# Column pieces ahead of strip pieces, the doubled identity added behind the row sums, and new load and operation orders in a graph layer with a layer norm

## The diff under test

Five things change. The four column pieces of tile 0 are loaded ahead of its strip pieces. The doubled identity is added by GpSimd after the sum of the rows instead of before it, and the degree takes the 2 as a constant; only the half of the tile that holds the diagonal waits for it. For tiles 0 and 1 a `fold` adds the first partial sums ahead of the last one. In the layer norm the root takes eps as its bias, straight from the variance. The lists of all engines get a new order; of most pairs, the first strip is loaded between the two halves of the block.

```diff
@@ sync @@
             load_col_piece(2)
             load_col_piece(3)
+            load_col_piece(0)
+            load_col_piece(1)
             load_strip_piece(0, 0)
             load_strip_piece(0, 1)
-            load_col_piece(0)
-            load_col_piece(1)
             load_strip_piece(0, 2)
             load_x(0)
             load_col(1)
+            load_strip_piece(1, 0)
             load_strip_piece(1, 1)
-            load_strip_piece(1, 0)
             load_x(1)
-            load_block(2, 0)
             load_block(2, 1)
             load_strip(2)
+            load_block(2, 0)
+            load_x(2)
+            load_strip(3)
+            load_block(4, 1)
             load_x(3)
-            load_strip(3)
-            load_x(2)
+            load_strip(4)
             load_block(4, 0)
-            load_block(4, 1)
-            load_strip(4)
             load_strip(5)
+            load_x(4)
             load_block(6, 1)
-            load_x(4)
+            load_strip(6)
             load_block(6, 0)
-            load_strip(6)
             load_x(5)
+            load_strip(7)
             load_x(6)
-            load_strip(7)
+            load_block(8, 1)
             load_x(7)
+            load_block(10, 0)
+            load_x(8)
+            load_strip(8)
             load_block(8, 0)
-            load_block(8, 1)
+            load_strip(10)
             load_block(10, 1)
-            load_strip(8)
-            load_x(8)
             load_strip(9)
+            load_x(10)
             load_x(9)
-            load_block(10, 0)
-            load_x(10)
-            load_strip(10)
...
@@ gpsimd @@
             def add_diagonal(t):
                 if t < NATURAL:
-                    pool.wait_ge(piece_in[t][-1], 16)
+                    pool.wait_ge(piece_done[t], 2)
                 else:
-                    pool.wait_ge(strip_in[t], 16)
+                    pool.wait_ge(sum_done, nth(SUM_ORDER, t))
...
@@ scalar, s_high @@
                     act.wait_ge(sum_done, nth(SUM_ORDER, t))
+                if half == t // HB:
+                    act.wait_ge(diag_done, nth(DIAG_ORDER, t))
...
@@ scalar, ln_root @@
                 act.wait_ge(var_ready, m + 1)
-                nc.scalar.activation(ln[:, m % 2, 1:2], ln[:, m % 2, 0:1], ACT.Sqrt).then_inc(lroot_done, 1)
+                act.wait_ge(eps_ready, 1)
+                nc.scalar.activation(ln[:, m % 2, 1:2], meanvar[:, m % 2, 1:2], ACT.Sqrt, bias=eps[:, 0:1]
+                                     ).then_inc(lroot_done, 1)
...
@@ vector @@
             def sum_rows(t):
                 dve.wait_ge(strip_in[t], 16)
-                dve.wait_ge(diag_done, nth(DIAG_ORDER, t))
                 dve.wait_ge(turned[t], 2)
...
+            def fold(t):
+                c = 4 * t
+                dve.wait_ge(piece_done[t], len(PIECES[t]) - 1)
+                if t == 0:
+                    nc.vector.tensor_scalar(partial[:, c + 3:c + 4], partial[:, c:c + 1], partial[:, c + 1:c + 2], 2.0,
+                                            ALU.add, ALU.add).then_inc(folded, 1)
...
             degree(5)
+            refine(4)
             prepare(5)
-            refine(4)
+            s_low(8)
+            z_low(4)
+            turn(7, 1)
+            refine(5)
             turn(6, 1)
-            z_low(4)
-            refine(5)
-            s_low(8)
-            turn(7, 1)
+            s_low(9)
+            turn(6, 0)
             turn(7, 0)
-            turn(6, 0)
-            s_low(9)
             sum_rows(6)
             z_low(5)
...
             add_part(2, 7)
-            turn(8, 1)
+            turn(8, 0)
+            turn(10, 0)
+            turn(11, 0)
+            turn(9, 0)
+            s_low(14)
             sum_rows(8)
-            s_low(14)
+            turn(10, 1)
             degree(8)
             prepare(8)
+            s_low(15)
             refine(8)
-            turn(9, 1)
-            z_low(8)
             sum_rows(9)
-            s_low(15)
-            turn(10, 0)
             s_low(16)
...
@@ tensor @@
                 transpose_batch(0, n)
-                busy(6 if n != CHUNK_ORDER[-1] else 30)
+                busy(2 if n != CHUNK_ORDER[-1] else 28)
```

More of the change, by code:

```diff
@@ L58, in gnn_resnorm_kernel @@
     EARLY_Z_END = 16
-    COPY_ORDER = [(0, 2), (0, 3), (0, 0), (0, 1), (1, 2), (1, 3), (1, 0), (1, 1)]
-    ROOT_ORDER = [0, 1, 2, 3, 4, 5, 6, 7, 8, 9, 10, 11, 13, 12, 14, 15]
+    COPY_ORDER = [(0, 2), (0, 3), (0, 0), (0, 1), (1, 2), (1, 3), (1, 1), (1, 0)]
+    ROOT_ORDER = [0, 1, 2, 3, 4, 5, 6, 7, 8, 9, 10, 11, 12, 13, 14, 15]
     SH_ORDER = [0, 2, 1, 3, 4, 5, 6, 7, 8, 9, 10, 11, 12, 13, 14, 15, 16, 17, 18, 19, 20, 21, 22, 23, 24, 25, 26, 27, 28, 29, 30, 31]
@@ L65, in gnn_resnorm_kernel @@
     ZL_ORDER = [0, 1, 2, 3, 4, 5, 6, 7, 8, 9, 10, 11, 12, 13, 14, 15, 16, 17]
-    DEG_ORDER = [0, 1, 2, 3, 4, 5, 6, 7, 8, 9, 10, 11, 13, 12, 14, 15]
+    DEG_ORDER = [0, 1, 2, 3, 4, 5, 6, 7, 8, 9, 10, 11, 12, 13, 14, 15]
     PREP_ORDER = [0, 1, 2, 3, 4, 5, 6, 7, 8, 9, 10, 11, 12, 13, 14, 15]
     DINV_ORDER = [0, 1, 2, 3, 4, 5, 6, 7, 8, 9, 10, 11, 12, 13, 14, 15]
-    DIAG_ORDER = [1, 2, 3, 4, 5, 6, 7, 8, 9, 10, 11, 12, 13, 14, 15]
+    DIAG_ORDER = [0, 1, 2, 3, 4, 5, 6, 7, 8, 9, 10, 11, 12, 13, 14, 15]
     SUM_ORDER = [2, 3, 4, 5, 6, 7, 8, 9, 10, 11, 12, 13, 14, 15]
@@ L121, in gnn_resnorm_kernel @@
         stats = at("stats", [2, 6], F32, room(48))
+        eps = at("eps", [1], F32, room(4))
         meanvar = at("meanvar", [2, 2], F32, room(16))
@@ L143, in gnn_resnorm_kernel @@
         sum_done = sem("sum_done")
-        first_diag_done = sem("first_diag_done")
+        folded = sem("folded")
         diag_done = sem("diag_done")
@@ L163, in gnn_resnorm_kernel @@
         half_done = sem("half_done")
+        eps_ready = sem("eps_ready")
         y_read = sem("y_read")
@@ L302, in _ @@
             load_col(1)
+            load_strip_piece(1, 0)
             load_strip_piece(1, 1)
-            load_strip_piece(1, 0)
             load_x(1)
-            load_block(2, 0)
             load_block(2, 1)
             load_strip(2)
+            load_block(2, 0)
+            load_x(2)
+            load_strip(3)
+            load_block(4, 1)
             load_x(3)
-            load_strip(3)
-            load_x(2)
+            load_strip(4)
             load_block(4, 0)
-            load_block(4, 1)
-            load_strip(4)
             load_strip(5)
+            load_x(4)
             load_block(6, 1)
-            load_x(4)
+            load_strip(6)
             load_block(6, 0)
-            load_strip(6)
             load_x(5)
+            load_strip(7)
             load_x(6)
-            load_strip(7)
+            load_block(8, 1)
             load_x(7)
+            load_block(10, 0)
+            load_x(8)
+            load_strip(8)
             load_block(8, 0)
-            load_block(8, 1)
+            load_strip(10)
             load_block(10, 1)
-            load_strip(8)
-            load_x(8)
             load_strip(9)
+            load_x(10)
             load_x(9)
-            load_block(10, 0)
-            load_x(10)
-            load_strip(10)
+            load_x(11)
             load_strip(11)
-            load_x(11)
+            load_block(12, 0)
             load_block(12, 1)
-            load_block(12, 0)
             load_block(14, 1)
@@ L340, in _ @@
             load_strip(12)
+            load_x(12)
             load_strip(13)
-            load_x(12)
             load_strip(14)
             load_x(13)
+            load_x(14)
             load_strip(15)
-            load_x(14)
             load_x(15)
@@ L370, in _ @@
         def _(pool):
+            nc.gpsimd.memset(eps[:, :], LN_EPS).then_inc(eps_ready, 1)
             nc.gpsimd.memset(ident[:, :], 0.0).then_inc(ident_ready, 1)
@@ L386, in _ @@
             pool.wait_ge(ident_ready, 3)
+            add_diagonal(0)
             add_diagonal(1)
@@ L471, in _ @@
             copy_turned(0, 3)
-            s_high(0)
             copy_turned(0, 0)
             copy_turned(0, 1)
+            s_high(0)
             degree_root(0)
@@ L479, in _ @@
             copy_turned(1, 3)
+            copy_turned(1, 1)
             copy_turned(1, 0)
-            copy_turned(1, 1)
             s_high(1)
@@ L506, in _ @@
             save_part(1, 5)
+            save_part(1, 6)
             s_high(7)
-            save_part(1, 6)
             save_part(1, 7)
@@ L511, in _ @@
             s_high(8)
+            degree_root(5)
             z_high(4)
-            degree_root(5)
             s_high(9)
@@ L524, in _ @@
             s_high(14)
+            s_high(15)
             degree_root(8)
             z_high(8)
-            s_high(15)
             s_high(16)
             degree_root(9)
+            s_high(17)
             z_high(9)
-            s_high(17)
+            degree_root(10)
             s_high(18)
-            degree_root(10)
             z_high(10)
+            degree_root(11)
             s_high(19)
```

(137 more changed lines are left out.)

## What the kernel has to compute

```python
def adjacent_mat(adj):
    adj = adj + jnp.eye(adj.shape[0], dtype=adj.dtype)
    deg = jnp.sum(adj, axis=1)
    dinv = jnp.where(deg > 0, deg ** (-0.5), 0.0).astype(adj.dtype)
    return dinv[:, None] * adj * dinv[None, :]
...
    adj_n = adjacent_mat((A + A.T) * 0.5)      # A is adj
    y = A @ adj_n
    y = y @ x
...
out = _layernorm(x + y, axis=-1)               # mean and variance of each row, eps 1e-5
```

## The kernel as it stood

| what | value |
|---|---|
| time, median of 3 runs | 381.04 us (380.85 to 381.38) |
| time of the profiled execution | 380.84 us |
| its span | 379.0 us |
| TensorE busy | 365.6 us, 96% of the span |
| VectorE busy | 251.2 us, 66% |
| ScalarE busy | 117.6 us, 31% |
| GpSimd busy | 16.0 us, 4% |
| DMA queue of the loads | 46.67 MB, 47.1% of 16 engines over the span |
| DMA share, 65 to 70 us | 1.00 |
| half a `turn` (L600), mean | 1.233 us |
| a sum of rows (L603) of 2048 columns | 2.28 to 2.29 us |

### Profiler output for the unedited kernel

How to read it: one execution, slowest core, us unless ns; L and a number is a source line. 1 busy time by engine, 2 the same in 40 slices (tenths; PEclk the granted TensorE clock), 3 DMA queues, 4 the chain that set the end, 5 groups by cost and what they waited for, 6 DMA issues and landing times.

```text
span 379.0 us, 4380 instructions
## 1 busy us (share of the span) xinstructions
PE 365.6 (96%) x1626; PEld 302.9 (80%) x1626; DVE 251.2 (66%) x472; ACT 117.6 (31%) x188; POOL 16.0 (4%) x23
## 2 busy tenths in 40 slices
PE   6999999799999999999999999999999999999993
PEld 6878888588887888888888888888888888888882
DVE  1686988979979889987287818624555444445554
ACT  3474273221332224232653421222122212222210
POOL 1100030200010013000000000000000000000000
PEclk9899999899999999999999999999999999999998
DMA  7999999996999977100001001301110011111102
GB/s 200 327 208 314 221 281 253 295 207 198 277 298 205 161 246 236 69 29 0 28 3 55 1 2 55 111 2 55 55 58 31 24 57 55 55 57 55 55 29 84
DMA packets 73269, 46.95 MB, mean 124 GB/s; under 512 B 60320, under 2 KB 64416, under 8 KB 71456
## 3 DMA queue, kind: packets, MB, share of 16 engines
q1 hardware_dynamic: 73248, 46.67, 47.1%
HBM read 42.47 MB, written 4.19 MB: 123 GB/s over the span
## 4 chain that ended last, share of the span: by engine, by line
PE 78%; SPq 15%; DVE 3%; DMA 2%; issue 1%; POOL 0%; ACT 0%; DVEq 0%
PE bank L1038 15%; PE bank L1037 15%; PE bank L1036 15%; SPq L269 11%; PE bank L980 11%; PE bank L977 11%; PE bank L974 11%; SPq L282 2%; DMA strip<-in_adj 2%; DVE strip L603 1%; SPq L292 1%; SPq L287 0%; SPq L273 0%; POOL strip L384 0%; DVE ZL L679 0%
## 5 line engine op out<-in xcount | busy, mean ns | idle before, releaser
L977 PE MATMUL bank<-ZL,SH 128*128 128x512 f32 x248 | 97.5, 393 | 2.8 <-DVE ZL L679 2.8
L1036 PE MATMUL bank<-UH,ATH 128*128 128x512 f32 x256 | 99.6, 389 | 0.0
L1037 PE MATMUL bank<-UL,ATH 128*128 128x512 f32 x256 | 99.6, 389 | 0.0
L1038 PE MATMUL bank<-UH,ATL 128*128 128x512 f32 x256 | 99.6, 389 | 0.0
L974 PE MATMUL bank<-ZH,SH 128*128 128x512 f32 x248 | 97.1, 392 | 0.2 <-ACT ZH L433 0.2
L980 PE MATMUL bank<-ZH,SL 128*128 128x512 f32 x248 | 97.1, 392 | 0.2 <-DVE SL L673 0.2
L705 DVE TENSOR_TENSOR ATL<-AT,ATH 128x1024 fp32r<-128x1024 f32 (+2 forms) x48 | 40.3, 867 | 76.2 <-ACT ATH L461 76.2
L461 ACT ACTIVATE ATH<-AT 128x1024 fp32r<-128x1024 f32 (+2 forms) x48 | 37.1, 804 | 83.4 <-PE bank L1038 81.2
L426 ACT ACTIVATE SH<-strip 128x1024 fp32r<-128x1024 f32 (+2 forms) x48 | 37.6, 813 | 67.0 <-PE bank L980 59.5
L977 PEld LDWEIGHTS bank<-ZL,SH 128*128 128x128 f32 x248 | 46.9, 189 | 13.2 <-DVE ZL L679 3.5
L1037 PEld LDWEIGHTS bank<-UL,ATH 128*128 128x128 f32 x256 | 48.0, 188 | 10.1
(11 more groups left out here) (51 smaller groups left out, 164.4 us busy)
## 6 DMA issues: line engine op xcount, KB each, us to landing
AT<-in_adj SPq DMA_DIRECT2D x112, 128.0 KB, 3.8
strip<-in_adj SPq DMA_DIRECT2D x14, 1024.0 KB, 6.2
XZ<-in_x SPq DMA_DIRECT2D x18, 256.0 KB, 4.7
xr<-in_x SPq DMA_DIRECT2D x16, 256.0 KB, 2.7
out<-outr SPq DMA_DIRECT2D x16, 256.0 KB, 2.0
strip<-in_adj SPq DMA_DIRECT2D x3, 512.0 KB, 6.1
col<-in_adj SPq DMA_DIRECT2D x4, 256.0 KB, 5.1
col<-in_adj SPq DMA_DIRECT2D x1, 1024.0 KB, 10.4
```

The costliest lines, as they stand in the source:

```text
L977: nc.tensor.matmul(banks[b][:, :], wh, ZL[zs][:, :], start=False, stop=False)
L1036: nc.tensor.matmul(bank[:, :], wh, UH[:, k, :], start=opens and n == 0, stop=False)
L1037: nc.tensor.matmul(bank[:, :], wh, UL[:, k, :], start=False, stop=False)
L1038: last = nc.tensor.matmul(bank[:, :], wl, UH[:, k, :], start=False, stop=ends)
```

## A guess before measuring

The prediction took TensorE to bound the kernel, with DMA full around step 9. It summed 381.0 + 0.5 (step 9) + 2.8 (step 15) - 0.1 (last layer norm) = 384.2 us, range 379.4 to 386.4 us.

## Timing with the edit

Change in run time: +3.9%.

The changed kernel takes 395.2 us (median of 4 runs, 392.99 to 396.72) against 380.95 us before (median of 4 runs, 380.33 to 381.38): a ratio of 1.0386, with a 95% interval of 1.0343 to 1.0429. It is 14 us slower. Ratios and their intervals leave out runs in a slower state, which is told by a time over 1.5% above the fastest run of the same kernel; the medians hold every run. The profiled execution of the changed kernel took 394.77 us, with a span of 393.0 us, 14.0 us more than before.

A forecast was written before the change was run, and what follows sets the result against it.

The forecast's parts named there:

- the wait at step 15: VectorE's split, behind the turn of late block (10,1), ends at about 108 to 111 us; stall and lowered clock 2.5 to 3 us.
- the time of the release: Strip 10 waits for VectorE's split s_low(14), which cannot end before about 97.8 us.
- the sum: Whole kernel: 381.0 + 0.5 + 2.8 - 0.1 = 384.2 us.
- A second term: Load queue: block (10,1), queued behind strip 10, lands about 7 to 8 us after the release; its eight issues take 4.58 us.
- The lowered clock: TensorE's slower clock with the stall at step 15, counted within that stall's 2.5 to 3 us.
- The head: Kernel start: first product some 3 us earlier, step 1 only about 1.5 us earlier, that gain lost at step 9.
- Step 9: TensorE waits for ZL behind two turns and a sum on VectorE; ZL ends near 72.5 us, about 0.5 us later.
- The last layer norm: End of the kernel: its path loses one operation of 0.15 us.

## Looking back

### Why the prediction was wrong

The main cause of the 14 us: in the new order of loads the halves (8,0) and (10,1) of two column blocks stand behind strips 8 and 10, and each of these strips may only be issued when VectorE has split the tile that had its buffer. VectorE, whose list puts the turns of those halves ahead of the next split, waits 4.99 us and 9.39 us for them, because the queue had stood empty until each strip could be issued (from 82 to 87.6 us and from 98 to 103.7 us). TensorE waits 2.69 us and 7.36 us for the splits of steps 14 and 15, and then runs some microseconds at half its clock. With only these two halves moved ahead of the strips, and all else of the change kept, the kernel took 382.5 us in place of 395.2 us.

- I forecast 384.2 us, with 386.4 us as the upper end, and slower as the likeliest side. Slower was right, and so was the wait at step 15 for a half of block 10 behind strip 10; the size was far off: 3 us forecast, 14 us measured.
- The step that failed is the time of the release. The prediction let the split of step 14 end at about 97.8 us, the earliest that ScalarE's half of the work allows, and started the queue's next part from there. But that split stands in VectorE's list behind four turns, the first of which needs the half (8,0), which itself stands behind strip 8. It ended at 103.7 us, and it cost a stall of its own at step 14, which the sum did not hold: 2.69 us of wait and 1.5 us of lowered clock. The stall at step 15, for which the sum held 2.8 us, took 10.1 us with its lowered clock. I followed one transfer behind a waiting strip and missed that there were two of them in a chain.
- A second term was mis-sized: from the issue of strip 10 to the start of the turn of the half behind it I took 7 to 8 us; it took 11.6 us (103.73 to 115.31 us). Two transfers of 1 MB go through the queue there; the eight issues of the half, 4.58 us where I read them in the kernel before, took 7.14 us behind the strip. The half behind strip 8 took nearly as long, 10.3 us (87.61 to 97.91 us).
- The lowered clock was in the sum as part of 2.5 to 3 us for the stall at step 15. By the spacing of the matmuls it took 1.5 us after the first wait and 2.7 us after the second.
- The head: I expected the first product 3 us earlier and step 1 about 1.5 us earlier. The first product came 2.6 us earlier (14.45 us against 17.05 us), step 1 0.69 us. That the head's gain would not reach the end held: at the split of step 14 the kernels were 0.1 us apart (95.21 us against 95.30 us).
- Step 9: I expected it about 0.5 us later, as two turns and a sum stand behind a half of block 6, for which I took 67.2 us. In the profiled execution of the changed kernel that half was there by 66.46 us, and step 9 resumed 0.2 us earlier (71.73 us against 71.94 us). But one execution does not settle this term. The three kernels with one edit each have the same lists up to there, and in their executions VectorE waited for that half until 68.68, 68.41 and 67.55 us, and step 9 resumed at 73.96, 73.69 and 72.83 us, 0.9 to 2.0 us later than in the one profiled execution before. So the mechanism of this term was right in three of four executions, and its time differs by 2 us from one to the next.
- The last layer norm was to lose 0.15 us from its path; from the last read of the bank to the output it shrank from 2.73 to 2.65 us.
- Was the list of VectorE to blame rather than the loads? With the two splits put ahead of the turns and the loads left late, the kernel took 389.8 us: steps 14 and 15 nearly lost their waits, but step 16 waited 3.9 us for tile 8. With the half of block 10 alone moved forward it took 386.1 us, and the wait of step 14 stayed at 2.82 us while the one of step 15 went. So the list decides at which step the late data are missed; that they are late is decided in the queue.
- The Trainium skill, page "DMA: Bandwidth & Descriptors", section "Anatomy of one DMA — SWDGE (gpsimd) path", says that a DMA engine does not wait on semaphores, and that any such wait is made by the sequencer that issues, before dispatch. The loads here are issued by SyncE, and their trace agrees: the DMA share is 0.00 from 82 to 88 us and from 98 to 104 us, up to the issue of each strip (87.61 and 103.73 us), while the eight issues of the half behind it, which themselves wait for nothing still to come, are held back with it.

What stays open: with the two halves moved forward, the rest of the change took 1.0048 of the time before (1.0005 to 1.0091), so it brought nothing and may cost 1 to 2 us. In the profiled execution of that kernel step 9 resumed 2.0 us later than before, and in three of the four executions with the new lists it was late; that would be the place to look. With one profiled execution of the kernel before, it is not shown that the new order does it, and which part of the change would is not shown either.

### What to carry to other kernels

In a queue that is issued in order, a transfer behind one that waits for a buffer waits with it: load what needs no buffer ahead of what does, above all where the consumer's list puts work on that data ahead of the very operation that frees the buffer. When an order of loads and an order of operations change together, follow the loop of both (issue, landing, turn, split, release, next issue) through every turn of it, and not one wait from the earliest time that it could end. In this kernel 2.6 us at the first product were 0.69 us at step 1 and 0.1 us at step 14: a gain at the head is worth only what is left of it at the next place where the load queue sets the pace.

### What the runs showed that was not expected

Whether a wait of TensorE costs a lowered clock afterwards did not follow from its length. At step 9 the clock fell to 0.50 after an idle time of 2.50 us before the change and of 2.02 us after it; with the two halves moved forward it stayed at 1.00 after 3.21 us there:

```profile
72.00:74.00 2.00, 0.04 (x1) 1.00 1.36 200
74.00:76.00 2.00, 2.00 (x9) 1.00 1.33 212
```

These are two windows of TensorE in that kernel (us; length; busy us and matmuls; granted clock; DMA share; GB/s). Likewise the wait of 2.82 us at step 14, with one half moved, left the matmuls behind it at full speed, and one of 2.69 us at the same step in the changed kernel did not. The kernel with the two halves moved forward resumed step 9 2.0 us later than the kernel before, but ScalarE started SH of step 14 only 0.6 us later (95.86 us against 95.30 us), and its span was the same, 379.0 us: it waited longer and then ran faster. The Trainium skill, page "TensorE: Matmul & The Clock Gate", section "Part 1: The HAM clock gate (the "warmup" mystery)", names two states of the clock gate, with 1.2 and 2.4 GHz; the trace agrees, with matmuls 0.43 us apart behind a wait at one level and 0.23 us at the other.
